# Layer-norm scaling on ScalarE, merged sine products and re-placed gate transposes in a gated cross-attention and mixture-of-experts block

### Which function is being tuned?

```python
def block(x, ctx, lens, g_x, g_f):              # x (16, 256, 256), ctx (16, 77, 256)
    q_in, k_in = layer_norm(_layernorm(x)) * ln_g + ln_b, layer_norm(ctx) * ln_g + ln_b
    q, k, v = q_in @ Wq + bq, k_in @ Wk + bk, k_in @ Wv + bv        # 16 heads of 64
    q, k = rope(q), rope(k)                      # v * cos + rotated v * sin
    attn = softmax(mask(q @ k.T / 8, lens))
    x = x + tanh(g_x) * ((attn @ v) @ Wo + bo)
    y = _layernorm(x)
    w, i = top_k(y @ gate_kernel, 2)             # 8 experts
    ffn = sum over the two of softmax(w) * ((silu(y @ w0[i]) * (y @ w1[i])) @ wo[i])
    return x + tanh(g_f) * ffn
```

### What was edited?

- Both layer norms end with `(x - mean) * rstd`. VectorE did this with one `tensor_scalar` for each block of 128 rows. Now VectorE computes only `nb = -mean * rstd`, a small tile, and ScalarE does `rstd * x + nb`: for `xin` and `cin` at the end of its step 0, for `xn2` in step 6, between the exponentials and the copy `oTh`.
- The two sine products of a rotary term (one for each half) are one GpSimd instruction each for queries and keys; it reads the halves in reverse order and takes both tables from adjoining columns of `cst`.
- GpSimd's wait for the routing of step 7 moves from the start of the step down to the subtraction `ql`, and the first two record stores come behind that subtraction.
- The four transposes of `xn2` for the gate move from `bP1`, end of step 6, to `bP0`, step 7, between the transposes of `o` and the output product. The copy `x2T` moves in the same way.

```diff
-        P0 = {"Q3": 0, "Tx": 1, "Q0": 1, "Q1": 1, "Q2": 1}
-        P1 = {"G": -2, "V1": 0, "Tc": 1, "K0": 1, "R": -2, "V0": 1, "X2": -1, "K1": 1}
+        P0 = {"Q3": 0, "Tx": 1, "Q0": 1, "Q1": 1, "Q2": 1, "X2": -1}
+        P1 = {"G": -2, "V1": 0, "Tc": 1, "K0": 1, "R": -2, "V0": 1, "K1": 1}
...
@@ tensor_step @@
+            if j == 7 and has(b - 1):
+                wait(pe, "p0_free", turn(P0, "X2", b, -1))
+                wait(pe, "xn2_done", b * T)
+                for t in range(T):
+                    for k in range(KC):
+                        last = nc.tensor.transpose(bP0[:, (t * KC + k) * P:(t * KC + k + 1) * P], xn2[:, t, k * P:(k + 1) * P], ident)
+                last.then_inc(s["p0_full"], 1)
+
             bb, jj = lag(b, j, 4)
...
             if j == 0 and has(b - 2):
                 wait(pe, "p1_free", turn(P1, "G", b, -2))
+                wait(pe, "p0_free", turn(P0, "X2", b - 1, -1) + 1)
...
-            if j == 6 and has(b - 1):
-                wait(pe, "p1_free", turn(P1, "X2", b, -1))
-                wait(pe, "xn2_done", b * T)
-                for t in range(T):
-                    for k in range(KC):
-                        last = nc.tensor.transpose(bP1[:, (t * KC + k) * P:(t * KC + k + 1) * P], xn2[:, t, k * P:(k + 1) * P], ident)
-                last.then_inc(s["p1_full"], 1)
...
@@ scalar_step @@
                 last.then_inc(s["exp_done"], 1)
+            if j == 6 and has(b - 1):
+                wait(act, "ln2_shift", b)
+                wait(act, "xn_out", (b - 1) * 16)
+                if has(b - 2):
+                    wait(act, "p0_full", turn(P0, "X2", b - 1, -1) + 1)
+                for t in range(T):
+                    nc.scalar.activation(xn2[:, t, :], xres[:, t, :], ACT.Identity, bias=nb2[:, t:t + 1],
+                                         scale=rstd2[:, t:t + 1]).then_inc(s["xn2_done"], 1)
             bb, jj = lag(b, j, 3)
...
+            if j == 7 and has(b - 1):
+                wait(act, "p0_full", turn(P0, "X2", b, -1) + 1)
+                nc.scalar.activation(x2T[:, :, :, :].rearrange("p t k q -> p (t k q)"), bP0[:, :], ACT.Copy).then_inc(s["p0_free"], 1)
...
-            if j == 6 and has(b - 1):
-                wait(act, "p1_full", turn(P1, "X2", b, -1) + 1)
-                nc.scalar.activation(x2T[:, :, :, :].rearrange("p t k q -> p (t k q)"), bP1[:, :], ACT.Copy).then_inc(s["p1_free"], 1)
+            if j == 0 and has(b + 1):
+                wait(act, "ln1_shift", (b + 2) * 2)
+                for t in range(T):
+                    nc.scalar.activation(xin[:, t, :], xin[:, t, :], ACT.Identity, bias=nb[:, t:t + 1], scale=rstd[:, t:t + 1]).then_inc(s["xn_done"], 1)
+                nc.scalar.activation(cin[0:SK, :], cin[0:SK, :], ACT.Identity, bias=nb[0:SK, 2:3], scale=rstd[0:SK, 2:3]).then_inc(s["xn_done"], 1)
...
@@ the ScalarE program, at its start @@
+            scalar_step(act, *NORM0[1])
             act.wait_ge(s["scales_ready"], 1)
...
@@ vector_step @@
                 wait(dve, "ln1_pow", (b + 2) * 2)
-                for t in range(T):
-                    V.tensor_scalar(xin[:, t, :], xin[:, t, :], mv[:, t, 0:1], rstd[:, t:t + 1], ALU.subtract, ALU.mult).then_inc(s["xn_done"], 1)
-                V.tensor_scalar(cin[0:SK, :], cin[0:SK, :], mv[0:SK, 2, 0:1], rstd[0:SK, 2:3], ALU.subtract, ALU.mult).then_inc(s["xn_done"], 1)
+                wait(dve, "xn_done", (b + 1) * 3)
+                V.scalar_tensor_tensor(nb[:, 0:T], mv[:, 0:T, 0], -1.0, rstd[:, 0:T], ALU.mult, ALU.mult).then_inc(s["ln1_shift"], 1)
+                V.scalar_tensor_tensor(nb[0:SK, 2:3], mv[0:SK, 2, 0:1], -1.0, rstd[0:SK, 2:3], ALU.mult, ALU.mult).then_inc(s["ln1_shift"], 1)
...
                 wait(dve, "ln2_pow", b)
-                wait(dve, "xn_out", c * 16)
-                if has(b - 2):
-                    wait(dve, "p1_full", turn(P1, "X2", b, -2) + 1)
-                for t in range(T):
-                    V.tensor_scalar(xn2[:, t, :], xres[:, t, :], mv2[:, t, 0:1], rstd2[:, t:t + 1], ALU.subtract, ALU.mult).then_inc(s["xn2_done"], 1)
+                wait(dve, "xn2_done", c * T)
+                V.scalar_tensor_tensor(nb2[:, :], mv2[:, :, 0], -1.0, rstd2[:, :], ALU.mult, ALU.mult).then_inc(s["ln2_shift"], 1)
...
@@ gpsimd_step @@
+        sines = cst[:, C_SINN:C_SINN + 2 * S].rearrange("p (a s) -> p a s", a=2)
...
-            if j == 7 and has(b - 2):
-                wait(pool, "route2", (b - 1) * NR2)
...
-                for a, col in ((0, C_SINN), (1, C_SIN)):
-                    Q.tensor_tensor(kt2[:, :, a, :], ks[:, :, 1 - a, :], cst[:, col:col + SK].unsqueeze(1).broadcast_to([P, 2, SK]),
-                                    ALU.mult).then_inc(s["kt2_done"], 1)
+                Q.tensor_tensor(kt2[:, :, :, :], ks[:, :, ::-1, :], sines[:, :, 0:SK].unsqueeze(1).broadcast_to([P, 2, 2, SK]),
+                                ALU.mult).then_inc(s["kt2_done"], 1)
...
-                for a, col in ((0, C_SINN), (1, C_SIN)):
-                    Q.tensor_tensor(qt2[:, a, :], qs[:, 1 - a, :], cst[:, col:col + S], ALU.mult).then_inc(s["qt2_done"], 1)
+                Q.tensor_tensor(qt2[:, :, :], qs[:, ::-1, :], sines, ALU.mult).then_inc(s["qt2_done"], 1)
...
-            if j == 7 and has(b - 2):
-                store_records((0, 1))
             for g, rel in due(b, j, Q_AT, 3):
                 c = b + rel
+                if j == 7 and has(b - 2):
+                    wait(pool, "route2", (b - 1) * NR2)
                 wait(pool, "q_hi", c * G + g + 1)
                 Q.tensor_tensor(ql[:, g, :, :], qp[:, :, :], qh[:, g, :, :], ALU.subtract).then_inc(s["q_ready"], 1)
+            if j == 7 and has(b - 2):
+                if not due(b, j, Q_AT, 3):
+                    wait(pool, "route2", (b - 1) * NR2)
+                store_records((0, 1))
```

More of the change, by code:

```diff
@@ L109, in flamingo @@
         xres, xn2 = sb("xres", [P, T, D], f32), sb("xn2", [P, T, D], f32)
+        nb, nb2 = sb("nb", [P, 3], f32), sb("nb2", [P, T], f32)
         st2, mv2 = sb("st2", [P, T, 6], f32), sb("mv2", [P, T, 2], f32)
@@ L142, in flamingo @@
                  "x_in xres_in w_in x1_out xn_out list_filled list_out "
-                 "ln1 ln1_pow xn_done ln2 ln2_pow xn2_done "
+                 "ln1 ln1_pow ln1_shift xn_done ln2 ln2_pow ln2_shift xn2_done "
                  "p0_full p0_free p1_full p1_free xT_hi cT_hi v_hi "
@@ L667, in scalar_step @@
                 wait(act, "kt1_done", c * 2 + half)
-                wait(act, "kt2_done", (c * 2 + half) * 2)
+                wait(act, "kt2_done", c * 2 + half)
                 for i in range(4):
@@ L677, in scalar_step @@
                 wait(act, "qt1_done", c * G + g)
-                wait(act, "qt2_done", (c * G + g) * 2)
+                wait(act, "qt2_done", c * G + g)
                 for a in range(2):
@@ L806, in vector_step @@
                 wait(dve, "qt1_done", c * G + g + 1)
-                wait(dve, "qt2_done", (c * G + g + 1) * 2)
+                wait(dve, "qt2_done", c * G + g + 1)
                 wait(dve, "q_ready", c * G + g)
@@ L1052, in gpsimd_step @@
                 wait(pool, "kt1_done", c * 2 + half + 1)
-                wait(pool, "kt2_done", (c * 2 + half + 1) * 2)
+                wait(pool, "kt2_done", c * 2 + half + 1)
                 wait(pool, "k_lo", c * 2 + half)
```

### What did one profiled run look like?

One profiled execution on the slowest core, in us unless ns is written; L12 is line 12 of the kernel. 1 busy time (PEld: TensorE's weight loads), 2 busy tenths in 40 slices (PEclk: granted clock), 3 DMA queues, 4 the chain that ended last, 5 costly groups with the idle time before them and its releaser, 6 DMA issues.

```text
span 1021.0 us, 28199 instructions
## 1 busy us (share of the span) xinstructions
PE 929.7 (91%) x8690; PEld 694.3 (68%) x8691; DVE 698.6 (68%) x1796; ACT 550.4 (54%) x1575; POOL 629.5 (62%) x665
## 2 busy tenths in 40 slices
PE   6899999999999999999999998189999999999993
PEld 6678877777777777777777776146666666666662
DVE  6669899999999999999999978323333333333331
ACT  3567766666666766766766665034343343434331
POOL 2757667867777776776776774435545555555552
PEclk9899999999999999999999999589999999999997
DMA  6212231321221221321221221013333333333432
GB/s 220 60 34 67 68 79 32 77 69 30 77 68 31 80 65 33 84 58 36 81 58 48 58 59 39 26 34 62 56 51 57 57 58 55 56 58 52 62 53 26
DMA packets 94484, 60.58 MB, mean 59 GB/s; under 512 B 54699, under 2 KB 87171, under 8 KB 94435
## 3 DMA queue, kind: packets, MB, share of 16 engines
q1 hardware_dynamic: 78754, 41.25, 14.9%
q0 software_dynamic: 15680, 18.69, 11.4%
HBM read 36.57 MB, written 18.29 MB: 54 GB/s over the span
## 4 chain that ended last, share of the span: by engine, by line
DMA 28%; PE 24%; issue 17%; DVE 16%; ACT 9%; POOL 3%; SPq 1%; DVEq 1%; ACTq 1%; POOLq 0%
DMA out_dram<-o,pair 26%; PE bank L369 5%; PE bank L371 5%; PE bank L370 5%; ACT e L617 3%; PE bank L423 3%; DVE qp L809 3%; DVE nmx L757 2%; ACT oTh L624 2%; DVE vl L842 2%; PE bank L562 1%; PE bank L413 1%; PE bank L445 1%; PE bank L464 1%; POOL pair_list L1098 1%
## 5 line engine op out<-in xcount | busy, mean ns | idle before, releaser
L617 ACT ACTIVATE e<-bank,nmx 128x77 f32<-128x77 f32 x512 | 124.1, 329 | 145.4 <-DVE nmx L757 145.3
L1111 POOL DMA_INDIRECT out_dram<-o,pair x71 | 112.1, 1579 | 140.0 <-ACT o L708 87.2
L922 DVE TENSOR_TENSOR xTl<-bank,xTh 128x256 bf16<-128x256 f32 x71 | 30.2, 425 | 218.4 <-ACT xTh L692 218.4
L1061 POOL TENSOR_TENSOR qt<-qs,cst 128x256 f32<-128x256 f32 x128 | 97.1, 778 | 56.7 <-DVE tok L915 30.9
L692 ACT ACTIVATE xTh<-bank 128x256 f16<-128x256 f32 x71 | 27.2, 383 | 191.3 <-PE bank L531 191.3
L1073 POOL TENSOR_TENSOR ql<-qp,qh 128x512 bf16<-128x512 f32 x64 | 81.9, 1279 | 67.4 <-ACT qh L642 67.1
L423 PE MATMUL bank<-cst,e 128*77 128x128 f32 x512 | 84.7, 288 | 16.4 <-ACT e L617 16.4
L763 DVE TENSOR_TENSOR pTl<-bank,pTh 77x512 bf16<-77x512 f32 x128 | 86.8, 678 | 15.3 <-ACT pTh L609 15.2
L609 ACT ACTIVATE pTh<-bank 77x512 f16<-77x512 f32 x128 | 77.0, 601 | 36.3 <-PE bank L423 36.1
L1106 POOL DMA_INDIRECT xin<-xn_rows,pair x71 | 69.9, 984 | 38.2 <-issue 20.1
L369 PE MATMUL bank<-kbd,qh 128*128 128x308 f16 x256 | 76.2, 298 | 4.9 <-DMA kbd<-kst 3.6
(11 more groups left out here) (204 smaller groups left out, 3137.6 us busy)
## 6 DMA issues: line engine op xcount, KB each, us to landing
stage<-in_L_ffn_w_kernel_dram SPq DMA_DIRECT2D x32, 256.0 KB
kbd<-kst SPq DMA_DIRECT2D x128, 38.5 KB, 2.2
xin<-in_x_dram SPq DMA_DIRECT2D x16, 256.0 KB
stage<-in_L_ffn_wo_kernel_dram SPq DMA_DIRECT2D x16, 256.0 KB
xres<-in_x_dram SPq DMA_DIRECT2D x16, 256.0 KB
out_dram<-xres SPq DMA_DIRECT2D x16, 256.0 KB, 2.2
xn_rows<-xn SPq DMA_DIRECT2D x16, 256.0 KB, 2.4
cin<-in_ctx_dram SPq DMA_DIRECT2D x16, 77.0 KB
```

Source lines behind the costliest of these rows:

```text
L617: last = nc.scalar.activation(e[:, j % 2, cols], bS[j % 2][:, cols], ACT.Exp, bias=nmx[:, j % 2, h:h + 1])
L1061: Q.tensor_tensor(qt2[:, a, :], qs[:, 1 - a, :], cst[:, col:col + S], ALU.mult).then_inc(s["qt2_done"], 1)
L1111: Q.indirect_dma_start(out, bass.IndirectOffsetOnAxis(pair[:, kk, 0:1], 0), yw[:, kk % 2, :], None, compute_op=ALU.add).then_inc(s["scatte ...
```

### What were the times without the change?

| | before |
|---|---|
| measured, median of 3 | 1021.9 us (1021.29 to 1022.48) |
| profiled execution, its own time | 1023.14 us |
| its span in the trace | 1021.0 us |
| mean granted TensorE clock | 0.976 of full speed |

### What did the forecast say?

VectorE was taken to set the attention stage's pace, with TensorE's waits capping the gain. Shedding 2.2 us less 0.7 left 1.5, about 1.0 us a sequence with unevenness, 16 us in all: 1006 us, range 995 to 1019.

### Did it help?

The kernel now needs 2.0% more time.

The changed kernel takes 1042.2 us (median of 4, 1039.85 to 1045.39) against 1021.6 us; the ratio is 1.0201, 95% interval 1.0177 to 1.0226. It is slower by 20.6 us, where 16 us of gain were forecast. The profiled execution took 1040.6 us, with a span of 1038.8 us at a granted clock of 0.975, against 0.976 before, so the clock is no part of it.

What follows compares the result with a forecast made beforehand.

Steps and rivals of the forecast that it cites:

- the moved wait counted as harmless: GpSimd, attention stage: its 28.7 us of waiting for the last routing instruction shrinks, so a sequence's last rotary product comes earlier.
- The size of VectorE's relief: VectorE, attention stage: normalising of 2.8 us a sequence removed, three small products of 0.6 us added, about 2.2 us shed.
- ScalarE's two passes ahead of the copy `oTh` in step 6: Step 6: the residual's pass ahead of the output's high part, for which VectorE waits, costs 0.7 us a sequence.
- A pass: ScalarE: five added passes of about 0.4 us, 2.0 us a sequence, to fit in 9.9 us of waiting.
- The strongest way to a slower time: ScalarE's passes delay exponentials and high parts, all 2.0 us exposed, over 1.7 us recovered; near 1028 us; slower: chance 0.09.
- The gate transposes: TensorE: moving them frees the key bank earlier, recovering part of a 5.6 us wait.
- The length of a sequence: Attention stage: 13 sequences in 480 us, 36.9 us each.

### Why was the prediction wrong?

**The direction.** 1006 us were forecast, 1042.2 us measured. The main cause of the loss is that GpSimd's wait for the routing was moved. Before, GpSimd waited at the start of step 7 until VectorE's last routing operation. Without that wait its sine product starts as soon as VectorE's sum `qp` has freed the product's buffer, which is in the middle of the routing operations, and VectorE's cast of four columns stands still until the product ends: 1.25 us instead of 0.16 us. This happens in 12 sequences, so the cast alone costs 12 x 1.09 = 13 us. With that wait alone put back in the changed kernel the ratio to the kernel before fell from 1.0201 to 1.0057, a difference of 1.4% or 15 us, and the cast took 0.16 us again. The wait and the two record stores moved together, in the kernel before and with nothing else changed, cost 2.3% (1044.5 us against 1019.6 us on that chip).

**The step that failed: the moved wait counted as harmless.** The prediction counted GpSimd's 28.7 us of waiting in 480 us as something that shrinks to the good, and put nothing into its sum for what GpSimd's product would do to VectorE. The wait shrank, and nothing came of it: the subtraction behind the product then waited for ScalarE's high part instead (GpSimd's wait for `qh` rose from 47.9 to 89.0 us). What the wait had done was to keep GpSimd's long product away from VectorE, which sets the pace, while VectorE ran six small operations. The profile of the kernel before had a sign of it: two instructions of the same form, `vv<-mv` on two columns, took 223 ns at one place and 1204 ns at another (VectorE's groups, 100 to 580 us).

```profile
L865 DVE TENSOR_SCALAR vv<-mv 128x2 f32<-128x2 f32 x13 | 15.7, 1204 | 0.4
...
L826 DVE TENSOR_SCALAR vv<-mv 128x2 f32<-128x2 f32 x13 | 2.9, 223 | 0.4
```

The slow one stood beside a GpSimd subtraction and ended 0.03 us after it (VectorE's and GpSimd's timeline of the kernel before):

```profile
375.38 1.28 DVE L865 TENSOR_SCALAR vv<-mv 128x2 f32<-128x2 f32 x1
```

```profile
375.46 1.17 POOL L1073 TENSOR_TENSOR ql<-qp,qh 128x512 bf16<-128x512 f32 x1
```

The Trainium skill, SBUF — State Buffer, Who interferes with whom, says that VectorE and GpSimd share one pair of ports, that the one that issues first holds it for the whole instruction, and that the other is blocked for that time. The same section names casts and `tensor_scalar`, where their operands allow a mode that uses both ports, and `tensor_tensor` with both inputs in SBUF, as VectorE's instructions that meet GpSimd there. This case's trace agrees on the blocking: the cast of 162 ns took 1248 ns and ended with the product. Which of the two was first can't be read from the recorded starts when they are this close: `vv` above has its start 0.08 us ahead of the subtraction and is the one that stood still.

**The size of VectorE's relief.** Forecast were 2.2 us a sequence, and that term was right: the passes taken away were 2.8 us a sequence, and the three small products that came in their place take 0.17, 0.16 and 0.16 us, so 2.3 us went. VectorE's busy time fell by less, from 35.1 to 33.5 us a sequence, because other instructions changed in length: the cast of `tok` took 1.09 us more, the cast `idxf` 0.48 us more and each of the four sums `qp` 0.13 us more on average, while the slow `vv` took 1.03 us less and `oh` 0.48 us less.

**Where the relief went.** With GpSimd's whole old order of step 7 put back in the changed kernel, it still took 1.0054 of the time before, not less. The prediction named one place, ScalarE's two passes ahead of the copy `oTh` in step 6, and put it at 0.7 us a sequence. VectorE's wait there is 1.14 us, against 0.16 us before, so it cost 0.98 us. Over the stage the waits for ScalarE's `oTh` and `pTh` rose together from 18.4 us to 36.3 us in 480, with 5.4 us for `vh` on top. With those two passes moved behind the other work of step 6, the ratio fell from 1.0054 to 0.9938, so this place alone ate 1.2%. A second place was not in the prediction: the three passes for `xin` and `cin` at the end of ScalarE's step 0 stand ahead of the copy `pTh` of step 1. VectorE waits for that copy 0.67 us a sequence in the changed kernel and 1.43 us with the two `xn2` passes moved, and not at all before. So the best of these kernels, with GpSimd's old order and the `xn2` passes last, had sequences of 37.1 us against 37.6 us, 6 us less in all, where 16 us were forecast. A pass was also priced too low: 0.4 us was taken, 0.59 to 0.61 us measured. The Trainium skill, ScalarE: Activation LUTs, What ACT_TABLE_LOAD costs, gives 186 ns plus 0.833 ns for each column plus about 93 ns for each operand read by pointer; for 256 columns with scale and bias by pointer that is an estimate of 585 ns. The trace agrees within 4%, with 593 ns for `xin` and 610 ns for `xn2`.

**The strongest way to a slower time.** It was ScalarE's passes in front of the exponentials and high parts, ending at 1028 us. Without GpSimd's new order the kernel took 1.0054 of the time before, 1027 us by the 1021.6 us of the kernel before. That this is so near is in part luck, as the path was another: TensorE's wait for the exponentials rose only from 14.1 to 18.6 us in 480, while VectorE's waits for the copies `oTh`, `pTh` and `vh` rose from 18.4 to 44.1 us. What made the kernel 1042 us was not among the rivals.

**The gate transposes.** Freeing the key bank was counted as a small gain. Their move seems to be worth something else: with the passes on ScalarE and the transposes left at the end of step 6, TensorE waited 21.0 us in 480 for them, and the kernel took 1.0112; in the changed kernel with GpSimd's old order, where they come a step later, that wait is gone and the ratio is 1.0054. The two kernels differ in the merged sine products as well, and their intervals touch, so the gain of the move is not shown by itself. The wait that was hoped away (5.6 us for `vl`) left the list, and 5.3 us for `oTl` came in its place.

**The length of a sequence.** It was read as 36.9 us, from 13 occurrences in 480 us; by the starts of the maximum it is 37.6 us. This is small beside the rest.

What stays open: neither the merged sine product nor the moved transposes were run alone. The merged product takes 1.37 us, where the pair that it replaces took 1.51 us (78.7 us in 52 pairs), but it also shuts VectorE out in one piece. Step 0's passes on ScalarE were not put anywhere else. And the place of the two record stores was tried alone only in the changed kernel, where no cost showed.

### What carries over to other kernels?

A wait on an engine off the critical path can be worth keeping, because it decides which of VectorE's instructions its long ones run beside; before it is moved, look at what the pacing engine does in the stretch that the other one enters, and at small instructions whose time differs between two places. Work that is moved off the pacing engine should stand behind everything for which that engine waits in order: here two passes of 1.1 us together in the wrong place cost 1.2%, twice the 0.6% by which the kernel was faster once they stood in the right one. A gain in busy time is only a ceiling until the waits that replace it have been read.

### What did the hardware show beside that?

A loss of 1.02 us in a sequence came and went from one sequence to the next, and no run shows what decides it. In step 4 GpSimd's subtraction of a weight and VectorE's sum `qp` start within 0.03 us of each other, and one of them stands still for the other; in the traces GpSimd's start is the earlier one in both outcomes. In the kernel before, VectorE mostly loses (GpSimd's and VectorE's timeline):

```profile
398.03 1.15 POOL L1078 TENSOR_TENSOR w1l<-stage,w1h 128x512 f32 x1
```

```profile
398.04 1.69 DVE L809 TENSOR_TENSOR qp<-qt 128x512 f32<-128x512 f32 x1
```

In one sequence of the changed kernel it was the other way about:

```profile
410.04 1.71 POOL L1093 TENSOR_TENSOR w1l<-stage,w1h 128x512 f32 x1
```

```profile
410.06 0.68 DVE L826 TENSOR_TENSOR qp<-qt 128x512 f32<-128x512 f32 x1
```

Where GpSimd gives way the sequence is 1.02 us shorter (38.26 against 39.27 us in the changed kernel, 36.68 against 37.73 us before). With the routing wait alone put back it happened in 8 of the 11 sequences of the profiled execution (1022.8 us), whose short sequences took 37.12 us and long ones 38.14 us. The median run of that kernel took 1027.8 us, which would fit with fewer short ones, but only the one execution has a trace. So the traces of two kernels are best compared sequence by sequence of the same kind: long ones are 37.7 us before, 39.3 us changed, and 38.1 us with the wait back.
